# Down products of a mixture of experts as three one-pass products of high and low parts

## The diff under test

The down product becomes three one-pass products into the same bank: low weights by high tile, high weights by high tile, high weights by low tile. ScalarE makes the high part of each gated tile (`high_hidden`), VectorE the low part by subtraction (`low_hidden`), both in four buffers. The down weights are split once per call, during the first pair, by ScalarE and GpSimd. The down product of a step is issued three steps behind instead of two, and the copy of the finished output moves one step later on ScalarE. The parts lie in a tensor `SPLIT` of type F32R that shares its memory with the scratch space of other stages.

```diff
 def down(g):
-    pe.wait_ge(m_h, g + 1)
     u = g % nu
     if u == 0 and g:
         pe.wait_ge(m_yt, g // nu)
     m = ch[u % nch][1]
-    mm(bank(5), w(pre + "_down", u * D, D, rows=m), m_hid[0:m, g % 3, :], start=(u == 0), stop=(u == nu - 1)).then_inc(m_down, 1)
+    if g < nu and g % nch == 0:
+        pe.wait_ge(m_dl, g // nch + 1)
+    hi, lo = m_hidhi[0:m, g % 4, :], m_hidlo[0:m, g % 4, :]
+    whi, wlo = m_dhi[0:m, u * D:u * D + D], m_dlo[0:m, u * D:u * D + D]
+    pe.wait_ge(m_hh, g + 1)
+    mm(bank(5), wlo, hi, start=(u == 0), stop=False)
+    mm(bank(5), whi, hi, start=False, stop=False)
+    pe.wait_ge(m_hl, g + 1)
+    mm(bank(5), whi, lo, start=False, stop=(u == nu - 1)).then_inc(m_down, 1)
...
-            if g >= 2:
-                down(g - 2)
+            if g >= 3:
+                down(g - 3)
...
 # ScalarE
+def high_down(e):
+    a = e * nch * D
+    A(m_dhi[:, a:a + nch * D], w(pre + "_down", a, nch * D), ACT.Identity).then_inc(m_dh, 1)
+
+def high_hidden(g):
+    m = ch[g % nch][1]
+    act.wait_ge(m_h, g + 1)
+    if g >= 4:
+        act.wait_ge(m_down, g - 3)
+    A(m_hidhi[0:m, g % 4, :], m_hid[0:m, g % 3, :], ACT.Identity).then_inc(m_hh, 1)
...
 A(m_sg[0:m, g % 3, :], PS[0:m, 1 + g % 2, :], ACT.Silu).then_inc(m_silu, 1)
 if g == 1:
     take_routes(0)
-if p and u == 1:
+if g:
+    high_hidden(g - 1)
+if p and u == 2:
...
 if u % nch == 0 and 1 <= g // nch < 8 * NPAIR - 1:
     high(g // nch + 1)
+if u % nch == nch - 1 and g // nch < 7:
+    high_down(g // nch + 1)
...
 # VectorE, in gated(g)
 if g >= 3:
-    dve.wait_ge(m_down, g - 2)
+    dve.wait_ge(m_hl, g - 2)
 TT(m_hid[0:m, g % 3, :], gate, PS[0:m, 3 + g % 2, :], ALU.mult).then_inc(m_h, 1)
+def low_hidden(g):
+    m = ch[g % nch][1]
+    dve.wait_ge(m_hh, g + 1)
+    if g >= 4:
+        dve.wait_ge(m_down, g - 3)
+    TT(m_hidlo[0:m, g % 4, :], m_hid[0:m, g % 3, :], m_hidhi[0:m, g % 4, :].bitcast(F32), ALU.subtract).then_inc(m_hl, 1)
...
 if g >= 2 or not first:
     gated(g)
+if g:
+    low_hidden(g - 1)
...
 # GpSimd, after the low part of the gate and up weights of an expert
+if p == 0:
+    pool.wait_ge(m_dh, e + 1)
+    a, b = e * nch * D, (e + 1) * nch * D
+    nc.gpsimd.tensor_tensor(m_dlo[:, a:b], w(pre + "_down", a, nch * D), m_dhi[:, a:b].bitcast(F32), ALU.subtract).then_inc(m_dl, 1)
```

More of the change, by code:

```diff
@@ L144, in build @@
         XP = sb("XP", [P, NSEQ, SEQ + 2])
-        SCR = sb("SCR", [P, 11 * J * CAUSAL + CAUSAL + SEQ])
-        SCR16 = SCR[:].bitcast(BF16)
         ROWS = sb("ROWS", [P, 3, G, TOK], F32R)
@@ L153, in build @@
         MAXHI = sb("MAXHI", [P, NT, H], F32R)
+        M_ROWS = 8 * TOK + 2 * E0 * len(CH0) * D
+        SCR_SIZE = 11 * J * CAUSAL + CAUSAL + SEQ
+        with nc.sbuf_tensor("SCR", [P, SCR_SIZE], F32) as SCR:
+            SCR16 = SCR[:].bitcast(BF16)
+        M_SPACE = sb("M_SPACE", [P, SCR_SIZE - M_ROWS])
+        SPLIT = sb("SPLIT", [P, M_ROWS], F32R)
         def scr(a, *shape):
@@ L209, in build @@
         m_down = sem("m_down")
+        m_hh = sem("m_hh")
+        m_hl = sem("m_hl")
+        m_dh = sem("m_dh")
+        m_dl = sem("m_dl")
         m_yt = sem("m_yt")
@@ L370, in build @@
         o_oT = [scr(k * O_SIZE + 7 * TOK, TOK) for k in range(2)]
-        m_sg = scr(0, 3, TOK)
-        m_hid = scr(3 * TOK, 3, TOK)
-        m_yT = scr(6 * TOK, TOK)
+        m_sg, m_hid = (M_SPACE[:, 3 * i * TOK:3 * (i + 1) * TOK].rearrange("p (a b) -> p a b", a=3) for i in range(2))
+        m_yT = M_SPACE[:, 6 * TOK:7 * TOK]
+        m_hidhi, m_hidlo = (SPLIT[:, 4 * i * TOK:4 * (i + 1) * TOK].rearrange("p (a b) -> p a b", a=4) for i in range(2))
+        m_dhi, m_dlo = (SPLIT[:, 8 * TOK + i * 8 * 3 * D:8 * TOK + (i + 1) * 8 * 3 * D] for i in range(2))
         rows_flat = ROWS[:].rearrange("p a g t -> p (a g t)")
@@ L866, in _ @@
                                 turn_routes(p + 1)
-                    down(NPAIR * nu - 2)
-                    down(NPAIR * nu - 1)
+                    for g in range(NPAIR * nu - 3, NPAIR * nu):
+                        down(g)
                     turn_output(NPAIR - 1)
@@ L907, in _ @@
                     high(1)
+                    high_down(0)
                     for g in range(NPAIR * nu):
@@ L930, in _ @@
                                 take_routes(p + 1)
+                    high_hidden(NPAIR * nu - 1)
                     act.wait_ge(m_down, NPAIR * nu)
@@ L1049, in _ @@
                                 routes(p + 1)
+                    low_hidden(NPAIR * nu - 1)
                     add_output(NPAIR - 1)
```

## The computation

```python
def _expert(x, wg, wu, wd):                       # calls 0 and 1: HID = 352
    return jax.nn.silu(x @ wg) * (x @ wu) @ wd
...
shared_out = _expert(x, shared_gate, shared_up, shared_down)
for e in range(n_exp):
    combined = combined + _expert(xf, routed_gate[e], routed_up[e], routed_down[e]) * weights[:, e:e + 1]
...
h = jax.nn.silu(jnp.einsum('td,edh->eth', xf, w1)) * jnp.einsum('td,edh->eth', xf, w2)   # calls 2 and 3: HID = 256
out_e = jnp.einsum('eth,ehd->etd', h, w3)
out = jnp.einsum('etd,te->td', out_e, weight)
```

## The kernel as it stood

| | |
|---|---|
| median of three runs | 2280.62 us (2277.34 to 2282.05) |
| profiled execution, its own time | 2278.59 us |
| its span | 2276.7 us |
| mean granted TensorE clock | 0.860 |
| TensorE (PE) busy | 1919.4 us, 84% |
| VectorE (DVE) busy | 1542.1 us, 68% |
| ScalarE (ACT) busy | 1056.1 us, 46% |
| GpSimd (POOL) busy | 385.9 us, 17% |
| down matmuls, line 831 | 640 records for 320 products, 342.9 us |
| products of gate and up, lines 811, 812, 813 | 640 each, 366.7, 257.6 and 258.7 us |

### Its profile

The page is one execution under the profiler, slowest core; times in us unless marked ns, Lnnn a source line. Parts: engine busy times, 40 slices in busy tenths (PEclk is TensorE's granted clock), DMA queues, the critical chain, the costliest instruction groups (busy, mean ns, idle before and its releaser), DMA issues. The chain is left out here.

```text
span 2276.7 us, 29278 instructions
## 1 busy us (share of the span) xinstructions
PE 1919.4 (84%) x10328; PEld 1143.6 (50%) x10328; DVE 1542.1 (68%) x2906; ACT 1056.1 (46%) x1619; POOL 385.9 (17%) x304
## 2 busy tenths in 40 slices
PE   6699987699987775799979987888787759997999
PEld 4466655466653343456545643444444435654555
DVE  4466654466656997666456648999999956663665
ACT  3334423344422230144434438989898823443443
POOL 1122211122213651200022220000000020001222
PEclk9899997799996787599979996767687559997999
DMA  4000000000001000000000000000000000000000
GB/s 171 0 1 1 1 1 0 0 1 0 1 13 44 0 0 0 1 1 2 1 1 1 1 1 1 1 1 1 1 1 1 1 1 2 1 2 1 5 5 10
DMA packets 5086, 15.78 MB, mean 7 GB/s; under 512 B 208, under 2 KB 4304, under 8 KB 4432
## 3 DMA queue, kind: packets, MB, share of 16 engines
q1 hardware_dynamic: 4944, 13.91, 1.6%
HBM read 12.86 MB, written 1.05 MB: 6 GB/s over the span
## 5 line engine op out<-in xcount | busy, mean ns | idle before, releaser
L914 ACT ACTIVATE SCR<-PS 128x512 f32<-128x512 f32 x320 | 190.9, 597 | 482.6 <-PE PS L813 482.3
L1002 DVE TENSOR_TENSOR SCR<-SCR,PS 128x512 f32<-128x512 f32 (+1 forms) x296 | 203.2, 687 | 279.8 <-ACT SCR L914 266.3
L811 PE MATMUL PS<-ROWS 128*128 128x512 f32 (+1 forms) x640 | 366.7, 573 | 3.3 <-DVE SCR L1005 3.3
L831 PE MATMUL PS<-SCR,W 128*128 128x512 f32 (+1 forms) x640 | 342.9, 618 | 1.6 <-DVE SCR L1005 1.6
L1061 POOL TENSOR_TENSOR ROWS<-W,ROWS 128x704 fp32r<-128x704 f32 (+1 forms) x128 | 192.4, 1503 | 605.6 <-ACT ROWS L880 605.6
L813 PE MATMUL PS<-ROWS 128*128 128x512 f32 (+1 forms) x640 | 258.7, 404 | 0.0
L812 PE MATMUL PS<-ROWS 128*128 128x512 f32 (+1 forms) x640 | 257.6, 402 | 0.0
L1005 DVE TENSOR_TENSOR SCR<-SCR,PS 128x512 f32<-128x512 f32 x320 | 219.5, 686 | 51.5 <-ACT SCR L914 41.4
L487 POOL TENSOR_TENSOR rstd<-var,minus_half 128x2 f32<-128x2 f32 x96 | 66.0, 705 | 1105.6 <-DVE var L470 1105.4
L499 PE MATMUL PS<-SCR 128*32 128x256 f32 (+1 forms) x3072 | 188.7, 374 | 3.9 <-DVE YALL L1869 3.7
L1275 ACT ACTIVATE SCR<-PS 128x768 f32<-128x768 f32 x128 | 103.8, 811 | 147.2 <-PE PS L1178 146.2
(11 more groups left out here) (277 smaller groups left out, 3323.6 us busy)
## 6 DMA issues: line engine op xcount, KB each, us to landing
W<-in_w SPq DMA_DIRECT2D x1, 4418.0 KB, 15.3
W<-in_w SPq DMA_DIRECT2D x1, 3072.0 KB, 9.7
W<-in_w SPq DMA_DIRECT2D x1, 2106.0 KB, 19.7
W<-in_w SPq DMA_DIRECT2D x1, 1484.0 KB, 22.7
XALL<-in_x SPq DMA_DIRECT2D x4, 256.0 KB, 4.7
out<-XALL SPq DMA_DIRECT2D x4, 256.0 KB, 2.3
W<-in_w SPq DMA_DIRECT2D x1, 456.0 KB, 3.6
```

Of the source, the lines that this page charges most:

```text
L811: mm(o, m_whi[ge % 2][:, a:a + m], m_hthi_t[p % 2], start=True, stop=False)
L831: mm(bank(5), w(pre + "_down", u * D, D, rows=m), m_hid[0:m, g % 3, :], start=(u == 0), stop=(u == nu - 1)).then_inc(m_down, 1)
L914: A(m_sg[0:m, g % 3, :], PS[0:m, 1 + g % 2, :], ACT.Silu).then_inc(m_silu, 1)
L1002: then(TT(gate, gate, PS[0:m, 6 + e % 2, :], ALU.mult))
```

## On the chip

Change in run time: +2.9%.

The changed kernel takes 2345.47 us (2344.05 to 2349.69) against 2281.19 us: 64.28 us more, a ratio of 1.0288 with a 95% interval of 1.027 to 1.0306.

The account below looks back on a forecast made before the run. TensorE bounds each expert call before; after, VectorE is level with it and held by GpSimd. Twelve pairs at +3.4 or +1.8 us give +31 us, last pairs and tail about +12 us: 2325 us, range 2270 to 2375.

Parts of the forecast that it names:

- the hold: VectorE's new subtraction held behind GpSimd's operation once per expert: 0.8 us lost with three chunks, 0.6 us with two.
- TensorE's gain: Three one-pass down products save TensorE about 0.17 us a step, 0.2 us with the weight broadcast, at most 60 us.
- VectorE's work: Subtractions at 0.72 us each bring VectorE to 57.3 us a pair with three chunks and 41.2 us with two.
- the sum for calls 0 and 1: Expert calls with three chunks: 65 us a pair against 61.70 us, +3.4 us.
- bursts: Expert stage: routing work comes in bursts that two steps of buffering don't smooth out; no size given.
- the 12 us: The four last pairs and the longer tail add about 12 us.
- the sum for calls 2 and 3: Expert calls with two chunks: 47 us a pair against 45.21 us, +1.8 us.
- the way to the other side: Expert stage: subtractions fall between GpSimd's operations, TensorE keeps the lead, about 2250 us; chance of faster 0.16.
- TensorE keeps the lead: Expert stage, in the 2250 us case: TensorE stays the bounding engine, at 56.5 and 42 us a pair.

## Review

### Why the prediction was right, and which steps of it missed

The forecast was slower, 2325 us with a range of 2270 to 2375; the time is 2345.47 us. Its sum put some 26 us on calls 0 and 1 (three chunks per expert) and 17 us on calls 2 and 3 (two chunks); by the profiles they lost 22 and 49 us.

**The main cause: VectorE's new subtraction makes TensorE wait, by its own time and by the time in which GpSimd's weight split holds it.** With GpSimd's split of the gate and up weights cut to 16 columns the kernel took 2292.5 us instead of 2345.5; with VectorE's subtraction cut to 16 columns as well it took 2250.0 us; the kernel before with GpSimd's cut alone took 2273.2 us. In one sum: the hold 53.0 less 7.0 = 46.0 us, the subtraction's own time 42.5 us, and the three one-pass products with all else 2250.0 - 2273.2 = -23.2 us; together +65.3 us against 2280.2 us, the kernel before run beside the two with GpSimd's cut alone. The last two terms are good to some 6 us, as the runs with both cuts lie between 2244.7 and 2256.2 us. What the waits cost in clock is inside the first two.

**TensorE's gain was sized rightly where nothing waits.** The prediction put it at 0.17 to 0.2 us a step (0.2 us in 320 steps would be 64 us, not the 60 that it named as the most). In the last pair of call 2 an expert of two chunks went from 5.11 to 4.75 us, 0.18 us a step. In the last pair of call 0 an expert of three chunks went from 7.39 to 7.27 us only: VectorE was busy 21.5 of 21.8 us there, and TensorE waited for it. With GpSimd's split cut the same expert takes 6.89 us, 0.17 us a step. Of the 54 us or more that 320 steps would give, 23 us come through even with VectorE freed.

**The hold was foreseen, and sized near.** The prediction took 0.8 us per expert with three chunks and 0.6 us with two, from a single row in which a subtraction in SBUF took 1.65 instead of 0.69 us beside GpSimd. Measured: 64.3 us in calls 0 and 1, or 1.00 us per expert, and 36.8 us in calls 2 and 3, or 0.58 us. The reason was that GpSimd's work begins behind a Silu, just where VectorE comes to its subtraction; in the trace the 94 held ones begin 0.24 us (median) behind the start of GpSimd's instruction.

The page "SBUF — State Buffer" of the Trainium skill, section "SBUF: two separate sides", says that VectorE and GpSimd share a pair of SBUF ports as an exclusive lock, taken for a whole instruction, and that a VectorE instruction with two SBUF inputs counts against a GpSimd instruction that reads SBUF. The trace agrees: with the subtraction cut to sixteen columns one took 0.90 us beside GpSimd against a median of 0.168 us, and in the changed kernel 77 multiplications with an operand in PSUM that ran 0.3 us or more beside GpSimd's split took 0.687 us on average, 0.690 at most.

**VectorE's work was put too high, and the sum for calls 0 and 1 came near partly by luck.** The prediction counted 0.72 us for each subtraction and came to 65 us of VectorE's work in a pair, as if the longer engine's work set the pair. A middle pair does take 64.95 us (61.70 before), but VectorE is busy 58.5 us of it: behind an undisturbed subtraction the next instruction starts after 0.60 us, and 2.7 us a pair in which GpSimd held older instructions of VectorE in the kernel before are gone. TensorE is busy 58.7 us and idle 6.3 us, waiting for VectorE at the normalisation, the routing and some gated tiles. So the time is set by bursts, which the prediction named but put no price on. Nor did the 12 us come that the sum put on the last pairs and the tail: from the third addition of an output to the last each of the four calls is 1.1 to 2.4 us shorter than before. Instead the stretch up to the first addition, in which the down weights are split as well, is 5.5 to 7.7 us longer. Calls 0 and 1 lost 11.1 us each, and the sum gave some 13.

**What missed: the sum for calls 2 and 3.** By the same sum a pair of them takes 1.8 us more, and each call some 8 us. Measured: a middle pair of call 2 went from 45.1 to 54.8 us, and the two calls lost 25.1 and 23.4 us. The missing term is the clock behind the waits. TensorE idled 1.18 and 1.84 us in turn for the normalised tokens and 2.84 us for the routing weights, and after each of the two its matmuls started 0.43 us apart instead of 0.23 (1.2 instead of 2.4 GHz). In the kernel before these waits were 1.32 and 0.21 us, and the clock stayed up. With products without use in these waits the clock of calls 2 and 3 went from 0.87 and 0.86 to 0.94 and 0.93, a middle pair took 49.2 us, and the two calls together took 22.2 us less. What is left of their loss goes to the waits themselves and the added products; the runs don't separate the two.

The page "TensorE: Matmul & The Clock Gate" of the Trainium skill, section "What's actually happening", says that the slow clock is the rest state and activity releases it. The run with the filled waits agrees, with the clocks just named.

**What missed: the way to the other side.** The prediction's fastest case was 2250 us if the subtractions fell between GpSimd's operations. With nearly all of the hold away (709 ns on average instead of 1000) the kernel took 2292.5 us and was still slower than before. The step that failed is that TensorE keeps the lead when the totals of work are level: the routing and the normalisation come in bursts, and there the subtraction's own time is enough. In that run calls 0 and 1 were each 2.4 us shorter than before, and calls 2 and 3, at a clock of 0.91, each 12 us longer. 2250.0 us came only with the subtraction's own time gone too, which is not the case that the prediction had in mind.

Left open: in calls 2 and 3 the kernel with both subtractions cut took 196.1 us each, only 2 us less than before, where 64 steps of 0.18 us would give 11. Its trace has TensorE waiting 5.7 us for routing weights and 4.5 us for gated tiles in call 2, against 1.5 and 1.7 us before. Whether the later subtraction in the queue, ScalarE's rounding or the down product's lag of three steps makes these waits wasn't tried.

### What to carry to other kernels

An engine that shows 60% busy may still be the one that others wait for in the stretch where its bursts fall. Count a new instruction there with what it is held by, and look in the trace of before for one of the same kind beside the engine that held it: one such row gave the hold behind 128 weight splits to within a quarter. Before work is moved off TensorE, ask whether it will then wait for the engine that took the work over; a wait can cost the clock behind it as well as itself, here 22 of the 48 us that two stages lost.

### What the runs showed of the hardware that was not expected

A VectorE subtraction of 16 columns with both operands in SBUF was held as a long one is: median 168 ns, mean 521 ns over 288. With it cut all such subtractions still kept VectorE busy for 184 us, and with GpSimd's instruction cut too for 81 us; cutting GpSimd's alone freed 93 us of VectorE.

The hold goes to whichever comes second. Six subtractions of the changed kernel began 0.01 to 0.02 us ahead of GpSimd's weight split: they took 0.68 us as usual, and GpSimd's instruction 2.24 us instead of 1.71.

Filling TensorE's waits with products that nobody reads made two stages faster by 12.7 and 9.5 us: the clock granted in them rose from 0.87 and 0.86 to 0.94 and 0.93.
